# Retention's rotated queries and keys: the sum of two products moves from GpSimd to VectorE

**Profiler page.** One profiled execution on the slowest core, in us unless ns is written; L12 is line 12 of the kernel. 1 busy time (PEld: TensorE's weight loads), 2 busy tenths in 40 slices (PEclk: granted clock), 3 DMA queues, 4 the chain that ended last, 5 costly groups with the idle time before them and its releaser, 6 DMA issues.

```text
span 286.8 us, 4584 instructions
## 1 busy us (share of the span) xinstructions
PE 222.5 (78%) x1291; PEld 159.1 (55%) x1299; DVE 232.3 (81%) x582; ACT 155.7 (54%) x373; POOL 187.6 (65%) x248
## 2 busy tenths in 40 slices
PE   0578059998999999998649998897959587697462
PEld 0434055556999998987316765545636253354351
DVE  4587999997878999997847989989845898888953
ACT  1278637866454543454321545370462977679764
POOL 7040007986888888894699999899998359601110
PEclk9999775999999999999989999998897979789868
DMA  7581000000000000000000000000000000000011
GB/s 197 152 230 38 0 2 0 0 2 2 0 3 0 2 0 1 2 2 19 10 9 13 22 15 18 11 0 0 0 1 0 3 0 0 1 29 29 19 38 37
DMA packets 10864, 6.53 MB, mean 23 GB/s; under 512 B 2236, under 2 KB 10198, under 8 KB 10840
## 3 DMA queue, kind: packets, MB, share of 16 engines
q1 hardware_dynamic: 10840, 6.24, 7.9%
HBM read 5.19 MB, written 1.05 MB: 22 GB/s over the span
## 4 chain that ended last, share of the span: by engine, by line
PE 50%; DVE 19%; POOL 14%; issue 9%; ACT 5%; SPq 2%; DMA 1%; POOLq 0%; DVEq 0%; ACTq 0%
PE bank L1326 6%; PE bank L1207 5%; PE bank L1256 5%; PE bank L1269 5%; PE bank L1228 5%; POOL zv L410 4%; POOL bcs L424 3%; PE bank L1335 3%; PE bank L1169 2%; PE bank L1387 2%; POOL zv L399 2%; POOL bcs L440 2%; PE bank L1238 2%; DVE rotT L1082 1%; DVE hm L1091 1%
## 5 line engine op out<-in xcount | busy, mean ns | idle before, releaser
L1326 PE MATMUL bank<-zv,upper 128*128 128x512 f32 x64 | 33.6, 640 | 9.6 <-POOL zv L410 9.6
L410 POOL TENSOR_TENSOR zv<-zv 128x512 f32<-128x512 f32 x32 | 39.6, 1259 | 1.3
L334 POOL TENSOR_TENSOR kq<-rotT,hb_col 64x1024 f32<-64x1024 f32 x16 | 30.5, 1909 | 4.4 <-DVE dcoef L964 1.8
L1024 DVE TENSOR_TENSOR zv<-bank,zv 128x512 f32<-128x512 f32 x32 | 21.6, 687 | 10.2 <-PE bank L1326 9.5
L1326 PEld LDWEIGHTS bank<-zv,upper 128*128 128x128 f32 x64 | 11.5, 193 | 22.3 <-POOL zv L410 17.3
L447 POOL TENSOR_SCALAR hdq<-hm,wsc 128x1 f32<-128x1 f32 x16 | 4.6, 288 | 29.1 <-DVE hm L1094 29.1
L949 DVE TENSOR_TENSOR kq<-bank,rotT 64x512 f32<-64x512 f32 x32 | 21.9, 685 | 1.9 <-PE bank L1228 1.4
L1335 PEld LDWEIGHTS bank<-ident,zv 128*128 128x128 f32 x128 | 19.0, 215 | 7.8 <-issue 7.8
L564 ACT ACTIVATE dec<-bank 128x512 f32<-128x512 f32 x16 | 9.6, 598 | 25.1 <-PE bank L1240 25.1
L315 POOL TENSOR_TENSOR rt<-bcn,feat 128x128 f32<-128x128 f32 x16 | 7.5, 470 | 22.5 <-DVE dotq L898 22.5
L1387 PE MATMUL bank<-vc,w 128*128 128x512 f32 x32 | 19.5, 706 | 1.5 <-ACT vc L640 1.4
(11 more groups left out here) (249 smaller groups left out, 678.4 us busy)
## 6 DMA issues: line engine op xcount, KB each, us to landing
x<-in_x_dram SPq DMA_DIRECT2D x4, 256.0 KB, 3.8
hbs_row<-in_ctxT_dram SPq DMA_DIRECT2D x16, 64.0 KB, 1.9
out_dram<-xo SPq DMA_DIRECT2D x8, 128.0 KB, 1.8
w<-in_w_dram SPq DMA_DIRECT2D x2, 256.0 KB, 3.1
hb_row<-in_hb_row_dram SPq DMA_DIRECT2D x1, 260.0 KB
hbs_row<-in_hbs_row_dram SPq DMA_DIRECT2D x1, 260.0 KB
w_big<-in_w_big_dram SPq DMA_DIRECT2D x1, 256.0 KB
w_q<-in_w_q_dram SPq DMA_DIRECT2D x1, 256.0 KB, 3.0
```

What stands on the lines that cost most here:

```text
L334: gp.tensor_tensor(kq[rows, :, n % 2, :].rearrange("p (k h) s -> p k h s", k=2), rotT[rows, :, n, :].unsqueeze(2).broadcast_to([D - 2 * RO ...
L410: gp.tensor_tensor(outer[:, n % 2, half_, :].rearrange("p r (h e) -> p r h e", e=XE), keys[:, half_].unsqueeze(3).broadcast_to([128, XE // ...
L1024: ve.tensor_tensor(prod[:, half_, :].rearrange("p r (h e) -> p r h e", e=XE), bank[4 + 2 * (n % 2) + i][:, :].rearrange("p (r h e) -> p r ...
L1326: pe.matmul(bank[4 + 2 * (n % 2) + i][:, :], upper[:, :], half_.rearrange("p r d -> p (r d)"), start=True, stop=True).then_inc(s["csum_psu ...
```

**Old kernel.**

- median of 3 runs: 288.16 us
- the profiled execution: its own time, its span: 288.63 us, 286.8 us
- TensorE matmuls busy: 222.5 us (78%)
- VectorE (DVE) busy: 232.3 us (81%)
- GpSimd (POOL) busy: 187.6 us (65%)
- ScalarE (ACT) busy: 155.7 us (54%)
- chain that ended last: PE 50%; DVE 19%; POOL 14%; issue 9%

**Reference program.**

```python
x = x + attn(layernorm(x))          # state-space layer
x = x + xattn(layernorm(x), ctx)    # retention, 16 heads of 8 channels
x = x + ffn(layernorm(x))           # ternary weights, conv, silu

def xpos(x, downscale):             # cos_s, sin_s: constants of position and channel
    rot = jnp.stack((-x2, x1), axis=-1).reshape(x.shape)   # pairs swapped
    return x * cos_s + rot * sin_s  # two products and their sum

q, k, v = xpos(query @ W_Q), xpos(ctx @ W_K), ctx @ W_V
ret = ((q @ k.T) * decay_mask) @ v  # per head
ret = (ret - mean) / sqrt(var + eps)
return ret * silu(query @ g_w.T + g_b) @ out_w.T + out_b
```

**Modification.** GpSimd's function for the sum goes. VectorE makes the sum right behind the two products, after it has waited for its own two writes. The wait that keeps a slot of qk from being overwritten is now on the outer products of four sequences earlier, which GpSimd reads the keys for; the queries of that slot are read by VectorE itself. Consumers wait on the same semaphore as before.

```diff
-            def xpos_sum(n):
-
-                gp.wait_ge(s["qk_t"], 2 * n + 2)
-                due(gp, s["prod_ready"], 2 * (n - 3))
-                gp.tensor_tensor(qk[:, n % QUAD], qk1[:, n % 2], qk2[:, n % 2], ALU.add).then_inc(s["qk_ready"], 1)
-
             def outer_product(n):
...
             for n in range(B):
                 g, b = n // QUAD, n % QUAD
-                xpos_sum(n)
                 outer_product(n)
...
                 ve.tensor_tensor(qk2[:, n % 2].rearrange("p k (e r) -> p k e r", r=2), pair_swapped(bk, 0, D),
                                  xs[...].rearrange("p k (e r) -> p k e r", r=2), ALU.mult).then_inc(s["qk_t"], 1)
+                ve.wait_ge(s["qk_t"], 2 * n + 2)
+                due(ve, s["outer_ready"], 2 * (n - 3))
+                ve.tensor_tensor(qk[:, n % QUAD], qk1[:, n % 2], qk2[:, n % 2], ALU.add).then_inc(s["qk_ready"], 1)
```

**After the run.** Change in run time: -0.68%.

The changed kernel takes 287.08 us (median of 19 runs, 284.62 to 288.88); the kernel before, run beside it, 290.62 us (19 runs, 287.92 to 291.72). The ratio on record for the two is 0.9932, with a 95% interval from 0.9903 to 0.996: faster by 0.7%, or 2.0 us of the 288.16 us that stood at the start. It is not the quotient of the two medians, which would be 0.988 (3.5 us). The single runs of either kernel spread over some 4 us, so this ratio with its interval decides, here and in the experiments, and stretches are compared inside traces.

The account below looks back on a forecast made before the run. Three limits in turn were assumed: GpSimd's chain at the head, TensorE to 173.7 us, then GpSimd, with VectorE taking over. Savings of 1.1 and 1.6 us, less some 0.5, gave about 2.2 us: 285.9 us, range 282.8 to 289.2.

Parts of the forecast that it names:

- within 1%: Whole kernel: time within 1% of the kernel before, chance 0.51; faster by over 1% 0.34, slower by over 1% 0.15.
- The head of the stage: Stage start, chain through GpSimd: the sum of sequence 1 leaves the front of its outer product, saving 1.1 us.
- The stretch in which TensorE was busy without a gap: From 147 to 173.7 us: nothing saved, some 0.5 us perhaps lost where VectorE's own round is tight.
- VectorE takes over as the limit where GpSimd was: From 173.7 to 214.9 us: nine sums add 5.9 us to VectorE's 34.8; only some 1.6 us saved.
- A quieter GpSimd disturbs VectorE less: From 173.7 to 214.9 us: VectorE's load of 40.7 us shrinks by perhaps 1 us through less disturbance.
- The way to the other side: VectorE's adds wait for whole outer products, about 0.9 us each; both stretches lose about 0.5 and 1.7 us more: 289.2 us.

**Why the prediction came near in time and was wrong in a term.**

The main cause of the measured outcome: GpSimd without its 16 sums is worth 4.7 us of the retention stage (99.29 to 94.57 us when no engine made the sum; 1.5% or 4.5 us by time). With the sum on VectorE, where the change puts it, VectorE sets the pace and 3.5 us of that is given back, so that 1.2 us is left in the trace (98.08 us). By time the whole is 0.68% faster, 2.0 us, with an interval from 0.4% to 1.0%; that is 2.5 us given back, with intervals that just overlap. Of the 3.5 us, 2.1 come from the place of the sum: with the same sum made behind the query products the stage took 95.96 us, and TensorE lost nothing between sequences 2 and 7 (18.48 us, as before the change; 19.98 us with it). The split is less sure than these numbers look. A second trace of the changed kernel took 97.66 us, and of the 3.5 us 2.0 lie behind sequence 7, where the trace without a sum had one stretch of low TensorE clock fewer (mean granted clock 0.97 against 0.94).

- **Time and direction: near, in part by luck.** Forecast were 285.9 us, 0.8% under the kernel before, with within 1% as the likeliest case. Measured were 287.08 us, inside the range, and a ratio of 0.9932. Inside the first trace two terms missed in opposite ways: more was lost where TensorE was busy (2.2 us for 0.5) and more was won behind it (2.5 us for 1.6).
- **The head of the stage, 1.1 us to be saved: about right.** Part of sequence 1 starts 0.9 us earlier in one trace of the changed kernel and 0.5 us earlier in another. The sum did stand on the chain in front of the outer product.
- **The stretch in which TensorE was busy without a gap, 0.5 us to be lost: the term that failed.** From part of sequence 1 to part of sequence 7 the changed kernel lost 2.2 us in one trace and 1.3 in another. The prediction saw that VectorE and GpSimd hold each other up on SBUF, and spread this as an average of 0.25 us over the added instruction. But the added sum ran in 0.43 us in the median, almost untouched. The held one was the next addition with both operands in SBUF, that of the two halves (part), which went from 0.94 to 1.56 us in the median of the first trace and took some 1.7 us at worst in both (0.69 us alone). The sum sets GpSimd's outer products free, VectorE reads PSUM for 1.28 us, and then part meets the second outer product just begun and waits it out. VectorE's round, from one part to the next, became 4.03 us where TensorE's was 3.27. In the first trace this set in at sequence 2: TensorE waited for part and lost 1.5 us up to sequence 7 (18.48 to 19.98 us), and VectorE came 1.1 us later to part of that sequence. In the second it set in where TensorE's own round is 4.12 us: TensorE lost nothing, VectorE came 0.6 us late, and the rest of the 1.3 us stands at the start, where TensorE's clock was low for about 1 us longer. So the 0.5 us was near in one execution and less than a quarter of the loss in the other. With a wait that starts the outer products only behind part, part was back at 0.69 us in the median, VectorE's round at 3.50 and TensorE at 18.52, though the kernel waited for more.
- **The rule behind it.** The Trainium skill, in "SBUF — State Buffer", section "Who interferes with whom", says that a VectorE instruction with two SBUF inputs contends with a GpSimd instruction that reads SBUF. Its section "SBUF: two separate sides" adds that whichever of the two starts first gets the shared pair of ports for the whole instruction. The traces agree: part ended 0.54 us after the second outer product (170.08 against 169.54 us), while VectorE's two products with an operand in PSUM (L911, L913) stayed between 407 and 425 ns throughout.
- **VectorE takes over as the limit where GpSimd was: right.** Forecast were some 39.7 us of VectorE in the 41.20 us from 173.7 on; the trace shows 39.55, but that the number fits is luck: the forecast counted nine sums there at 0.65 us, less 1 us, and the traces have seven (GpSimd spent 6.41 us on them before, VectorE 3.11 us after). The rest of VectorE's growth is mostly part, 9.66 us there instead of 7.50. The chain's share of VectorE rises from 19% to 34%, that of GpSimd falls from 14% to 5%. The saving there was forecast as 1.6 us; from part of sequence 7 to the end of the stage it was 2.5 us in both traces.
- **A quieter GpSimd disturbs VectorE less: wrong.** GpSimd was 14.3 us less busy, and yet part grew from 1.00 to 1.27 us in the mean (1.09 in the second trace). With the same work on GpSimd, part's mean was 0.85 us when the sum stood behind the query products: when GpSimd runs counts here, not only how much.
- **The way to the other side, 0.9 us per sum and 289.2 us: near in cost, wrong in end.** The sum's mean of 0.50 us and part's growth of 0.26 make 0.77 us per sequence in the first trace, between the 0.65 us that was counted and the 0.9 us of this way. The last stretch still gained.

What stays open: how much of the differences behind sequence 7 is TensorE's clock. The kernel with the held-back outer products took 51.89 us there, at a granted clock of 1.00 throughout; the changed kernel took 55.29 us, with two stretches at 0.50. Open is also how much of the spread of 4 us between runs is the hold being entered early or late.

**What to carry to other kernels.**

When work moves from one engine to another that shares an access with it, look first at what the moved instruction sets free, and what its new engine does while that runs. Here the same sum, made one place later in the same engine's order, gave 1.4% instead of 0.7% (with wide, overlapping intervals); in the trace the other engine's long instructions then fell on reads of PSUM. The Trainium skill's "Perfetto Trace Analysis", section "Optimizing Scalar/DVE Operations", warns that moving operations between GpSimd and VectorE might not help because of their shared port; these runs agree in that a good part of the relief was given back (2.5 of 4.5 us by time), and the traces add that the order has a share in how much. A single trace can mislead here: a hold that one shows cost time here only where the held engine set the round, and TensorE's clock has to be compared stretch by stretch.

**What the runs showed that was not expected.**

- A wait more did not make the kernel slower, and perhaps faster: holding GpSimd back until part was done took the ratio from 0.9932 to 0.9881 (the intervals overlap), and VectorE's round from 4.03 to 3.50 us.
- VectorE's load cost 0.3 us of the stage (1.1 us by time) while GpSimd kept its sums, and 3.5 us (2.5 us by time) once GpSimd was relieved: in these runs the prices of the two halves of the change did not add.
- A held instruction got in between GpSimd's two outer products when it had come during the first: the sum that began at 169.34 ended at 170.22 us, and the pair took 2.46 us instead of 2.28. One that came as the second began waited that out.
